# One-hot matrices of 25 tiles with the tile innermost, and weights in three bfloat16 parts, in the degree stage of a graph network

## What was changed

The hot matrices are made for 25 tiles in one instruction, in two slots, with the tile as the innermost dimension; all are bfloat16. `lane_rep` holds every lane number 25 times. The weights are cut beforehand, in `attribute_parts`, into three bfloat16 parts that add up to them, by ScalarE and GpSimd. VectorE multiplies the window one-hot by each part. TensorE then does one bfloat16 matmul with 3 x 98 moving columns per tile in place of one float32 matmul with 128, and both of its operands are read with a step of 25 elements. VectorE adds the three sums at the end.

```diff
+TB = 25
+NT = TILES // TB
+        w_parts = split3(tables[:, 7 * TILES:10 * TILES], 3)
+        w_rest = tables[:, 10 * TILES:12 * TILES].bitcast(F32)
+        lane_rep = split3(sums[:, 10000:10000 + P * TB // 2].bitcast(BF16), P)
...
 def attribute_parts(...)
+        @block.scalar
+        def _(act):
+            act.activation(w_parts[:, 0, :], weight, ACT.Copy).then_inc(w_rounded, 1)
+            act.activation(lane_rep, lane_row[:, :].unsqueeze(2).to_broadcast([P, P, TB]), ACT.Copy)
+            act.wait_ge(w_left, 1)
+            act.activation(w_parts[:, 1, :], w_rest, ACT.Copy).then_inc(w_rounded, 1)
+
+        @block.gpsimd
+        def _(pool):
+            pool.wait_ge(w_rounded, 1)
+            pool.tensor_tensor(w_rest, weight, w_parts[:, 0, :], ALU.subtract).then_inc(w_left, 1)
+            pool.wait_ge(w_left, 1)
+            pool.wait_ge(w_rounded, 2)
+            pool.tensor_tensor(w_parts[:, 2, :], w_rest, w_parts[:, 1, :], ALU.subtract)
...
 def counts(...)
-        lo_hot = sb("lo_hot", [P, S, G, P], F32)
-        hi_hot = sb("hi_hot", [P, S, G, NW], BF16)
-        hi_weight = tables[:, 8 * TILES:8 * TILES + 2 * S * G * P].bitcast(F32).rearrange("p (a b c) -> p a b c", a=S, b=G)
+        lo_hot = sb("lo_hot", [P, 2, P, TB], BF16)
+        hi_hot = tables[:, 2 * TILES:2 * TILES + 2 * NW * TB].rearrange("p (a b c) -> p a b c", a=2, b=NW)
+        hi_weight = sums[:, 2600:2600 + 3 * NW * TB].bitcast(BF16).rearrange("p (a k b c) -> p a k b c", a=2, k=3, b=NW)
...
         @block.gpsimd
-            pool.memset(hi_weight[:, :, :, NW:], 0.0)
-            def body(g, s, use, _):
-                pool.wait_ge(hot_made, g + 1)
-                wait(pool, used, g - (S - 1))
-                pool.tensor_tensor(hi_weight[:, s, :, 0:NW], hi_hot[:, s, :, :],
-                                   cols(weight, g * G, G).unsqueeze(2).to_broadcast([P, G, NW]), ALU.mult).then_inc(weighted, 1)
-            over_groups(pool, NG, body)
...
         @block.vector
-                wait(dve, used, g - (S - 1))
-                dve.tensor_tensor(hi_hot[:, s, :, :], lane_row[:, 0:NW].unsqueeze(1).to_broadcast([P, G, NW]),
-                                  cols(src_hi, g * G, G).unsqueeze(2).to_broadcast([P, G, NW]), ALU.is_equal).then_inc(hot_made, 1)
-                dve.tensor_tensor(lo_hot[:, s, :, :], lane_row[:, :].unsqueeze(1).to_broadcast([P, G, P]),
-                                  cols(src_lo, g * G, G).unsqueeze(2).to_broadcast([P, G, P]), ALU.is_equal).then_inc(chain, 1)
-            over_groups(dve, NG, body)
+            def body(i, s, use):
+                wait(dve, used, i - 1)
+                dve.tensor_tensor(hi_hot[:, s, :, :], lane_rep[:, 0:NW, :], cols(src_hi, i * TB, TB).unsqueeze(1).to_broadcast([P, NW, TB]),
+                                  ALU.is_equal).then_inc(hi_made, 1)
+                dve.tensor_tensor(lo_hot[:, s, :, :], lane_rep, cols(src_lo, i * TB, TB).unsqueeze(1).to_broadcast([P, P, TB]), ALU.is_equal)
+                dve.wait_ge(hi_made, i + 1)
+                for k in range(3):
+                    last = dve.tensor_tensor(hi_weight[:, s, k, :, :], hi_hot[:, s, :, :],
+                                             cols(w_parts[:, k, :], i * TB, TB).unsqueeze(1).to_broadcast([P, NW, TB]), ALU.mult)
+                last.then_inc(hot_made, 1)
+            over_pairs(dve, NT, body)
...
         @block.tensor
-                for j in range(G):
-                    last = pe.matmul(ps_tile[0:NW, s % 2, j:j + 1], hi_hot[:, s, j, :], ones_bf[:, 0:1], start=True, stop=True)
+                wait(pe, evacuated, i - 1)
+                for j in range(TB):
+                    last = pe.matmul(ps_tile[0:NW, s, j:j + 1], hi_hot[:, s, :, j], ones_bf[:, 0:1], start=True, stop=True)
                 last.then_inc(counted, 1)
-                for j in range(G):
-                    last = pe.matmul(ps[:, 0:P], lo_hot[:, s, j, :], hi_weight[:, s, j, :], start=first and j == 0,
-                                     stop=last_one and j == G - 1, skip_group_check=True)
+                pe.wait_ge(hot_made, i + 1)
+                for j in range(TB):
+                    last = pe.matmul(split3(ps[:, 0:3 * NW], 3), lo_hot[:, s, :, j], hi_weight[:, s, :, :, j], start=first and j == 0,
+                                     stop=last_one and j == TB - 1, skip_group_check=True)
                 last.then_inc(used, 1)
```

More of the change, by code:

```diff
@@ L49 @@
 AHEAD = 3
+TB = 25
+NT = TILES // TB
+assert TILES == NT * TB and NT % 2 == 1
 assert NG * (NW - 1) < 1 << 16 and NW <= 1 << 7
@@ L181, in program @@
         attr_in_parts = ctx.enter_context(nc.semaphore("attr_parts_stored"))
-        attribute_parts(nc, attr, c_row, c_parts, tables, attr9, c_dram, attr_in_parts)
+        attribute_parts(nc, attr, c_row, c_parts, tables, attr9, c_dram, attr_in_parts, weight, w_parts, w_rest, lane_row, lane_rep)
         steps_table(nc, dst, before, node_id, table, rel_table, base_dram, sums, step_tab, rel_tab, base_col, base_lane, q_tab)
-        counts(nc, lane_row, ident, ones_bf, ones, before, tables, src_hi, src_lo, weight, moved, places, tile_base, sums, dinv, start_row, q_tab, attr_in_parts)
+        counts(nc, lane_rep, w_parts, ident, ones_bf, ones, before, tables, src_hi, src_lo, moved, places, tile_base, sums, dinv, start_row, q_tab, attr_in_parts)
         scaled_nodes(nc, x, xs, dinv, tables, acc, node_id, base_col, base_lane)
@@ L437, in _, with attribute_parts @@
             dve.tensor_tensor(packed[:, :], tab_i[:, 0, :], tab_i[:, 3, :], ALU.bitwise_or).then_inc(made, 1)
-def attribute_parts(nc, attr, c_row, c_parts, tables, attr9, c_dram, stored):
+def attribute_parts(nc, attr, c_row, c_parts, tables, attr9, c_dram, stored, weight, w_parts, w_rest, lane_row, lane_rep):
     with ExitStack() as ctx:
@@ L449, in attribute_parts @@
         chain, c_done, attr_done = (ctx.enter_context(nc.semaphore(n)) for n in ("parts_chain", "c_split", "attr_split"))
+        w_rounded, w_left = ctx.enter_context(nc.semaphore("w_rounded")), ctx.enter_context(nc.semaphore("w_left"))
         block = ctx.enter_context(nc.Block())
+        @block.scalar
[11 more added lines that the diff above has]
+            pool.tensor_tensor(w_parts[:, 2, :], w_rest, w_parts[:, 1, :], ALU.subtract)
         @block.sync
@@ L478, in _, with counts @@
             split_bf16(dve, then, wide[:, 0, :], wide[:, 1, :], [parts[:, i, :] for i in range(3)], attr_done)
-def counts(nc, lane_row, ident, ones_bf, ones, before, tables, src_hi, src_lo, weight, moved, places, tile_base, sums, dinv, start_row, q_tab, attr_in_parts):
+def counts(nc, lane_rep, w_parts, ident, ones_bf, ones, before, tables, src_hi, src_lo, moved, places, tile_base, sums, dinv, start_row, q_tab, attr_in_parts):
     ZG = 4
@@ L510, in counts @@
         groups = sb("groups", [NW, 1], F32)
-        steps_i = sums[0:NW, 2048:2048 + NG + 1].bitcast(I32)
+        steps_i = sums[0:NW, 1900:1900 + NG + 1].bitcast(I32)
         full = sums[0:NW, 3072:3072 + NG + 1]
@@ L520, in counts @@
         zeroed, zero_done = sem("zeros_made"), sem("zero_done")
-        hot_made, weighted, used = sem("hot_made"), sem("hot_weighted"), sem("hot_used")
+        hi_made, hot_made, used = sem("hi_hot_made"), sem("hot_made"), sem("hot_used")
         chain = sem("count_chain")
@@ L556, in _ @@
             pool.iota(steps_i[:, :], [[GE, NG + 1]], base=GE, channel_multiplier=0).then_inc(q_ready, 1)
-            pool.memset(hi_weight[:, :, :, NW:], 0.0)
-            def body(g, s, use, _):
-                pool.wait_ge(hot_made, g + 1)
-                wait(pool, used, g - (S - 1))
-                pool.tensor_tensor(hi_weight[:, s, :, 0:NW], hi_hot[:, s, :, :],
-                                   cols(weight, g * G, G).unsqueeze(2).to_broadcast([P, G, NW]), ALU.mult).then_inc(weighted, 1)
-            over_groups(pool, NG, body)
         @block.vector
         def _(dve):
-            def body(g, s, use, _):
-                wait(dve, used, g - (S - 1))
-                dve.tensor_tensor(hi_hot[:, s, :, :], lane_row[:, 0:NW].unsqueeze(1).to_broadcast([P, G, NW]),
-                                  cols(src_hi, g * G, G).unsqueeze(2).to_broadcast([P, G, NW]), ALU.is_equal).then_inc(hot_made, 1)
-                dve.tensor_tensor(lo_hot[:, s, :, :], lane_row[:, :].unsqueeze(1).to_broadcast([P, G, P]),
-                                  cols(src_lo, g * G, G).unsqueeze(2).to_broadcast([P, G, P]), ALU.is_equal).then_inc(chain, 1)
-            over_groups(dve, NG, body)
-            n = NG
+            def body(i, s, use):
[9 more added lines that the diff above has]
+            over_pairs(dve, NT, body)
+            n = 0
             def then(instruction):
@@ L585, in then @@
                 dve.wait_ge(chain, n)
-            dve.wait_ge(used, NG)
-            then(dve.tensor_scalar(deg[:, :], ps[:, 0:NW], 1.0, None, ALU.add))
+            dve.wait_ge(used, NT)
```

(30 more changed lines are left out.)

## What the kernel has to compute

```python
row = jnp.concatenate([edge_index[0], loop])          # src, and a self loop per node
w = jnp.concatenate([edge_weight, jnp.ones((N,), dtype=x.dtype)])
deg = jax.ops.segment_sum(w, row, num_segments=N)
dinv = jnp.where(deg > 0, safe ** (-0.5), 0.0)
norm_w = dinv[row] * w * dinv[col]
agg = jax.ops.segment_sum(norm_w[:, None] * x[col], row, num_segments=N)
```

## Baseline

| what | value |
|---|---|
| time, median of 3 runs | 13758.94 us (13747.78 to 13768.24) |
| the profiled execution, its own time | 13764.35 us |
| its span in the profile | 13762.3 us |
| busy in the span: TensorE matmul, weight load | 7624.6 us (55%), 5983.8 us (43%) |
| VectorE, ScalarE, GpSimd | 6073.1 us (44%), 2258.7 us (16%), 7577.7 us (55%) |
| window comparison L573, 625 times | 149.4 us (first) to 1474.6 us (last start) |
| busy between 1000 and 1300 us: TensorE, VectorE, GpSimd | 221.64, 300.00, 192.56 of 300 us |
| granted TensorE clock between 1000 and 1300 us, and between 1600 and 1800 us | 1.00, 0.50 of full speed |

### Its profile

The page is one execution under the profiler, slowest core; times in us unless marked ns, Lnnn a source line. Parts: engine busy times, 40 slices in busy tenths (PEclk is TensorE's granted clock), DMA queues, the critical chain, the costliest instruction groups (busy, mean ns, idle before and its releaser), DMA issues. The chain is left out here.

```text
span 13762.3 us, 232069 instructions
## 1 busy us (share of the span) xinstructions
PE 7624.6 (55%) x59805; PEld 5983.8 (43%) x59806; DVE 6073.1 (44%) x18225; ACT 2258.7 (16%) x7946; POOL 7577.7 (55%) x7653
## 2 busy tenths in 40 slices
PE   5777322222333333333566667777777777777779
PEld 4666211111111111111455456566565666666565
DVE  7999532333333333333899643333333333333333
ACT  0000011111111111111677300000000000000001
POOL 3666466666666666666555145555555555555552
PEclk9999655555555555555555555555555555555555
DMA  7200122222222222222344222222222222222221
GB/s 275 121 0 0 38 63 61 63 62 62 63 62 63 61 62 63 62 62 63 101 111 111 82 68 63 63 63 63 63 63 62 63 63 63 63 63 63 63 63 36
DMA packets 627617, 950.45 MB, mean 69 GB/s; under 512 B 202831, under 2 KB 381213, under 8 KB 627329
## 3 DMA queue, kind: packets, MB, share of 16 engines
q1 hardware_dynamic: 427582, 640.84, 15.7%
q0 software_dynamic: 200000, 309.20, 8.2%
HBM read 690.33 MB, written 259.09 MB: 69 GB/s over the span
## 5 line engine op out<-in xcount | busy, mean ns | idle before, releaser
L1251 POOL DMA_INDIRECT tables<-a_half,src_i x3125 | 2973.2, 951 | 2814.5 <-ACT src_i L1342 1937.2
L853 POOL DMA_INDIRECT moved<-tables,place x3125 | 3113.1, 996 | 1997.8 <-ACT tables L844 966.9
L815 PE MATMUL ps_rows<-tables,dst_hot 128*128 x10830 | 860.3, 239 | 3201.1 <-issue 2329.6
L815 PEld LDWEIGHTS ps_rows<-tables,dst_hot 128*128 128x128 bf16 x10830 | 682.9, 124 | 3652.8 <-issue 3607.9
L1372 PE MATMUL ps_msum<-tables,src_cols 128*128 128x64 f32 x6250 | 1580.9, 410 | 946.2 <-issue 945.1
L1372 PEld LDWEIGHTS ps_msum<-tables,src_cols 128*128 128x128 f32 x6250 | 1446.9, 322 | 1138.6 <-issue 1133.2
L773 DVE CUSTOM_DVE_ANT_0 junk<-ps_place,place_hot 128x98 f32<-128x98 f32 x3125 | 608.6, 254 | 2176.5 <-remote 1870.7
L843 ACT ACTIVATE tables<-ps_rows,edge_cols 128x64 f32<-128x64 f32 x3125 | 706.4, 332 | 4353.9 <-remote 3577.6
L1353 ACT ACTIVATE src_cols<-src_cols 128x640 f32<-128x640 f32 x625 | 460.3, 736 | 4971.4 <-DVE src_cols L1276 4186.8
L1370 PE MATMUL ps_msum<-tables,ones 128*1 128x64 f32 x6250 | 848.4, 305 | 518.3 <-issue 516.2
L1399 PE MATMUL ps_pre<-b_rows,tables 64*128 64x128 bf16 x9375 | 1110.6, 309 | 7.3 <-issue 7.3
(11 more groups left out here) (229 smaller groups left out, 10261.6 us busy)
## 6 DMA issues: line engine op xcount, KB each, us to landing
dst_rows<-in_dst SPq DMA_DIRECT2D x625, 320.0 KB
tables<-moved SPq DMA_DIRECT2D x723, 162.5 KB, 2.2
moved<-sums SPq DMA_DIRECT2D x180, 650.0 KB, 9.1
m_dst_rows<-in_dst SPq DMA_DIRECT2D x625, 160.0 KB
moved<-tables,place POOLq DMA_INDIRECT x3125
tables<-a_half,src_i POOLq DMA_INDIRECT x3125
b_rows<-b_half SPq DMA_DIRECT2D x625, 48.0 KB
base_rows<-tile_bases SPq DMA_DIRECT2D x625, 2.9 KB
```

The costliest lines, as they stand in the source:

```text
L815: last = pe.matmul(ps_rows[:, h, j * D:(j + 1) * D], dst_hot[:, slot, j * P:(j + 1) * P], cols(parts, win * (3 * D) + i * D, D), start=beg ...
L853: pool.indirect_dma_start(out=moved[:, :], out_offset=bass.IndirectOffsetOnAxis(ap=place[:, s, j:j + 1], axis=0), in_=rows[:, s, j, :], in ...
L1251: pool.indirect_dma_start(out=a_rows[:, s, j, :], out_offset=None, in_=a_dram[:, :], in_offset=bass.IndirectOffsetOnAxis(ap=src_i[:, s, j: ...
```

## Measured

Slower: a run takes 6.5% more time than it did.

The kernel after the change took 14652.08 us (median of 8 runs, 14631.83 to 14696.44) against 13763.49 us before (8 runs, 13747.78 to 13770.59): a ratio of 1.065, with a 95% interval of 1.0636 to 1.0665. It is slower by 889 us.

What follows compares the result with a forecast made beforehand. The prediction took VectorE to bound the degree stage, with TensorE perhaps close: 13759 - 415 (VectorE) + 70 (60 for TensorE's strided reads, 10 for cutting weights) = 13414 us; prediction 13415 us, range 13325 to 13760.

Steps and rivals of the forecast that it cites:

- VectorE at two elements a pass: Degree stage: five bfloat16 operations, contiguous innermost, take 6.8 us plus 0.5 us, 7.3 us a turn of 25 tiles, 910 us in all.
- The gain forecast at 415 us: Degree stage on VectorE: 125 new turns take 910 us where 625 old turns took 1325 us.
- strongest way to the other side: VectorE stays at one element a pass on rows of 25: 14.0 us a turn, 425 us more, 14190 us; slower overall 0.19.
- the old window comparison: VectorE before the change: bfloat16 with a broadcast innermost, 490 elements in 665 ns, taken as the full-size float32 rate.
- contiguous turn of 7.1 us: TensorE in the degree stage: 25 tiles at 0.285 us each, before any cost of reading 50 bytes apart.
- 8 to 10 us a turn: TensorE's turn in the degree stage, as the bound, if reading weights and moving columns 50 bytes apart costs something.
- 60 us into the sum: Added to the forecast time in case operands read 50 bytes apart make TensorE the bound of the degree stage.
- TensorE at over 10.6 us: Degree stage: a TensorE turn over 10.6 us would make the kernel slower; slower by over 0.2% overall had 0.19.
- 0.285 us a tile: TensorE in the degree stage: count 0.075 us, 294 moving columns at full clock 0.12 us, 128-column load 0.09 us.
- 10 us had been added for the cutting of the weights: Earlier stage: cutting the weights in three on GpSimd and ScalarE was to cost 10 us.

## Looking back

### Why the prediction was wrong

**The cause.** The change made TensorE the bound of the degree stage. With the tile innermost, TensorE reads each operand with a step of 50 bytes. A moving column then takes about 1.75 ns, where an adjacent one takes 0.43 ns at 2.4 GHz: a degree matmul of 294 moving columns takes 0.51 us instead of 0.127. A count matmul, which loads 98 columns and moves one, takes 0.20 us instead of 0.046 (from start to start in the kernel before). A turn of 25 tiles became 4.83 + 12.80 = 17.63 us, against 10.6 us before, and 125 turns of it are 879 of the 889 us. Shown by experiment: with only the moving columns of the degree matmul read from adjacent elements, and all else as it is after, the turn fell to 10.24 us and the kernel to 13512 us (one run), 86 us under the kernel before on that chip (13599 us); with only the lane one-hot's load made adjacent, the turn stayed within 0.1 us of its full length and the kernel at 14461 us. The number of columns, the output and VectorE's work beside it were the same in both, so it is the step of the moving columns, and the strided load of 128 columns hides behind them. The counts were not made adjacent in any run; that their step costs time is shown by loads of 98 columns with one moving column at five steps, 0.083 us each at 2 bytes and 0.180 us at 16 (from start to start, clock 0.50 for both).

**VectorE at two elements a pass (right).** The prediction took 7.3 us a turn for five bfloat16 operations with rows of 25 elements, where five old turns took 10.6 us. The operations ran at 0.54 ns an element, and with 24 of 25 degree matmuls left out the turns came every 7.38 us and the kernel took 384 us less than before. The rule is also in the Trainium skill, in the section "Performance modes — why throughput varies by op and dtype" of "Vector Engine (DVE) Microarchitecture Reference": a two-source operation with every operand 16 bits wide and an innermost step of one runs at two elements a cycle, and a pair may span two rows of odd length. The trace agrees: 2450 elements in rows of 25 in 1.48 us. The gain forecast at 415 us existed on VectorE and was hidden behind TensorE. The prediction's own strongest way to the other side, VectorE left at one element a pass, did not happen.

**What had slowed VectorE before (misread).** The prediction says that the old window comparison ran at 1.04 ns an element, 490 elements in 665 ns. That is the row of a later stage. In the degree stage the same operation took 1.47 us. The two, as minimum/median/maximum in ns:

```profile
L573 DVE TENSOR_TENSOR hi_hot<-lane_row,src_cols x625: 655/1466/1469, 149.4 to 1474.6; 128x490 bf16<-128x490 bf16 x157
L796 DVE TENSOR_TENSOR place_hot<-lane_row,src_cols x625: 648/669/725, 1603.6 to 6564.7; 128x490 bf16<-128x490 bf16 x157
```

In the degree stage too, the first three (149.42, 150.74 and 154.32 us) took 0.66 to 0.67 us; no GpSimd multiplication ran beside them, and one ran beside all that took 1.47 us. At 0.66 us, 25 tiles of the old comparisons would be about 10.6 - 5 x 0.8 = 6.6 us (an estimate from these rows). VectorE had lost some 4 us in 25 tiles beside GpSimd's multiplication, more than the 3.2 us that it gained; two elements a pass nearly paid for the three multiplications that it took over. This is read from overlap in one trace; no run took GpSimd's work away alone. It leaves the forecast of VectorE's new turn untouched.

**TensorE (the step that failed).** The prediction had a contiguous turn of 7.1 us, noted that both operands would be read 50 bytes apart, guessed "8 to 10 us a turn" and put 60 us into the sum. It was 17.63 us: the step added over 10 us a turn, not 1 to 3, and in place of 60 us it cost 125 x (17.63 - 7.38) = 1281 us. With that, and VectorE at 7.38 us, the sum comes to about 14650 us. The half-sentence that TensorE at over 10.6 us would turn the sign stood there and was given too little weight. The rows of before held no operand with a large step; the only strided one, the high halves of the moved rows at 4 bytes, cost nothing (240 ns beside 241 ns, at a granted clock of 0.50). That says little of a large step, or of full clock. In a run with five steps, 2, 4 and 8 bytes were nearly alike at a clock of 0.50 and 16 bytes doubled the time (0.246, 0.246, 0.262 and 0.52 us for 294 columns); at 1.00 already 8 bytes took 0.261 us, twice the 0.127 us of adjacent columns. The Trainium skill has this limit in the section "Memory Cachelines" of "Advanced Engine Details and Errata": SBUF has lines of 16 bytes, and it takes at least two hits on a line to hide its latency. The trace agrees with it at half clock only: two bfloat16 elements share such a line up to a step of 8 bytes and not at 16, but at full clock the step of 8 bytes was not hidden either. The page gives no price; the runs do, 0.89 ns a column at 8 bytes and about 1.75 from 16 bytes on.

**TensorE without the step (the size by luck).** The prediction had 0.285 us a tile: 0.075 for the count, 0.12 for the degree matmul at full clock and 0.09 for its load. With both operands of the degree matmul adjacent it took 0.21 us, which is 0.12 + 0.09, but not for that reason: the load hid behind the matmul, and the granted clock fell to 0.50 in part of each turn (0.246 us a matmul there, 0.127 us at 1.00). The turn was still 10.24 us, half of it the strided counts, and the ratio of that kernel to the one before was 0.9957 (0.9943 to 0.9971). So even without the step in the degree matmul, most of the 415 us would not have come. A kernel with the counts adjacent as well was not run, so whether this change could have paid with every operand adjacent stays open.

**The stage before (right in size, not in how).** 10 us had been added for the cutting of the weights on GpSimd and ScalarE; the first comparison starts 8.3 us later. The time is lost on VectorE, whose two conversions beside GpSimd took 8.0 us longer, as the last section shows.

### What to carry to other kernels

When a layout is changed to suit one engine, cost every engine that reads it: here VectorE gained 3.2 us in 25 tiles and TensorE lost over 10. For the moving columns, put a bound on the price before deciding: here 1.75 ns a column at steps of 16 bytes and more (four times an adjacent one at 2.4 GHz) and 0.89 ns at 8 bytes. And where two engines share a stage, compare the new time of the second with the old turn, since that decides the sign. Where an operation takes twice the time of the same operation in another stage, look first at what runs beside it.

### What the runs showed of the hardware that was not expected

The strided rate did not depend on TensorE's clock: 0.51 us for 294 columns at a granted 1.00, 0.52 at 0.97 and 0.525 at 0.50; and a strided count matmul took 0.200 us from start to start at 1.00 and at 0.50.

A strided load was dear alone and free beside a long matmul. A load of 98 columns with one moving column took 0.200 us, but a load of 128 columns with the same step fitted behind 294 adjacent moving columns in 0.128 us at a clock of 1.00 (0.127 us with the load adjacent too). Why the first takes longer was not tried.

The granted clock was 1.00 throughout the stage with strided matmuls, though TensorE then did less per microsecond, and fell to 0.50 in part of each turn once the degree matmuls were adjacent and short (5.3 us of them after 5 us of count matmuls). With one degree matmul a turn and VectorE as the bound, it was 1.00 again, with TensorE busy for 318 of 400 us. It fell during the count matmuls and came back during the degree matmuls. What decides this was not tried.

VectorE's conversions took longer beside a subtraction on GpSimd. Groups after, from 80 to 110 us, where the same two conversions had taken 1.79 us each before:

```profile
L473 POOL TENSOR_TENSOR tables<-tables 128x3125 bf16<-128x3125 f32 x1 | 8.1, 8094 | 3.0 <-ACT tables L465 3.0
L699 DVE CAST tables<-tables 128x3125 bf16<-128x3125 f32 x1 | 7.6, 7594 | 0.0
L470 POOL TENSOR_TENSOR tables<-edge_cols,tables 128x3125 f32<-128x3125 f32 x1 | 6.1, 6128 | 81.0 <-ACT tables L462 81.0
L697 DVE CAST tables<-tables 128x3125 bf16<-128x3125 f32 x1 | 4.0, 4039 | 5.5 <-DMA tables<-in_edge_weight 5.5
L700 DVE TENSOR_TENSOR tables<-tables 128x3125 bf16<-128x3125 f32 x1 | 3.4, 3418 | 0.0
```

The conversions took 4.0 and 7.6 us, 8.0 us more together, which is the 8.3 us by which the stage starts later; each ended 1.6 us after GpSimd's operation did (90.37 after 88.72 us, 101.44 after 99.80 us), as if it had waited for it. The float32 subtraction at L698 kept its 3.4 us though GpSimd ran beside it for 2.1 us. So not every operation is held; the window comparison before, with two bfloat16 operands, was (1.47 us in place of 0.66). All this is read from the overlap in time; it was not tried apart.
